# Graph steps and expert layer: groups of two batches in place of four

## What was changed

A group has two batches (`GB`) and there are eight groups; a half group (`q`, `p`) is two chunks of 128 rows from each of two batches. `s2` has right sides of 256 columns in place of 512, twice as many of them. `body(g)` handles the two batches of group g and the whole of the tail of group g - 1, except that the second choice, the positions and the scatters come one group later. The table has parts of 40, 8 and 23 tiles. `OLD`, the number of tiles that must have been put before the first results are read back, goes from 55 to 63, and the first of the 12 early sums from tile 61 to tile 68. The result ring has eight buffers. The scatters of the last group (16 in place of 32) are issued from tile 11 on, two in every third tile.

```diff
-GB = 4
+GB = 2
+NP = NC // 2
+QT = GB * NC // NP
...
-FIRST_SUM = 61
+FIRST_SUM = 68
...
-OLD = (2 * TOKENS // NG * (NG - 1) - STARTS[2] * SLOT + E * (SLOT - 1)) // SLOT + STARTS[2]
+OLD = (2 * TOKENS // NG * (NG - 2) - STARTS[1] * SLOT + E * (SLOT - 1)) // SLOT + STARTS[2]
 COLS = 2
-NY = 4
+NY = 8
...
@@ SyncE: what the first tiles wait for @@
-            for q in range(NC):
-                sp.wait_ge(moved(0, q), MOVED)
-                sp.wait_ge(moved(1, q), MOVED)
+            for g in (NG - 4, NG - 3):
+                for q in range(NP):
+                    sp.wait_ge(moved(g, q), moved_all(g))
             load_tiles(0, STARTS[1])
...
@@ GpSimd, before the tiles @@
-            for g in range(NG):
+            ln1_rstd(2, 0)
+            ln1_rstd(3, 1)
+            for g in range(1, NG):
                 if g > 1:
                     route(g - 2)
-                for j in range(GB):
-                    b = g * GB + j
-                    if g > 0 and j == 2:
-                        ln2_rstd(g - 1, 2)
-                        ln2_rstd(g - 1, 3)
-                    if g > 1:
-                        group_moves(g - 2, 4 * j, 4 * j + (4 if j == 2 else 2))
-                    ln1_rstd(b + 2, j % 2)
-                    if g > 1 and j != 2:
-                        group_moves(g - 2, 4 * j + 2, 4 * j + 4)
-                    if g > 0 and j == 1:
-                        ln2_rstd(g - 1, 0)
-                        ln2_rstd(g - 1, 1)
+                group_moves(g - 2, 0, 2)
+                if 2 * g + 2 < NB:
+                    ln1_rstd(2 * g + 2, 0)
+                group_moves(g - 2, 2, 3)
+                ln2_rstd(g - 1, 0)
+                group_moves(g - 2, 3, 4)
+                ln2_rstd(g - 1, 1)
+                group_moves(g - 2, 4, 7)
+                if 2 * g + 3 < NB:
+                    ln1_rstd(2 * g + 3, 1)
+                group_moves(g - 2, 7, 8)
             route(NG - 2)
-            group_moves(NG - 2, 0, 8)
...
@@ GpSimd, at the tiles @@
+            first_move = 11
...
             for t in range(NTILES):
-                if t < NC:
-                    ln2_rstd(NG - 1, t)
-                    group_moves(NG - 2, 8 + 2 * t, 10 + 2 * t)
+                if t == 0:
+                    group_moves(NG - 2, 0, 2)
+                elif t < 7:
+                    group_moves(NG - 2, t + 1, t + 2)
+                if 1 <= t <= NP:
+                    ln2_rstd(NG - 1, t - 1)
                 if t == first_move:
                     route(NG - 1)
-                if first_move <= t < first_move + 2 * len(moves16) and (t - first_move) % 3 < 2:
-                    n = (t - first_move) // 3 * 2 + (t - first_move) % 3
-                    if n < len(moves16):
-                        scatters(NG - 1, *moves16[n])
+                if t >= first_move and (t - first_move) % 3 == 0:
+                    n = (t - first_move) // 3
+                    group_moves(NG - 1, n, n + 1)
                 put_tile(t)
...
@@ VectorE @@
+            def body(g):
+                h, b0, b1 = g - 1, g * GB, g * GB + 1
+                if g > 1:
+                    second_choice(h - 1)
+                v_lo(b0, 0, 0)
+                if g > 1:
+                    gates(h - 1)
+                    place(h - 1)
+                u_all(h)
+                v_lo(b0, 0, 1)
+                next_lo(b1)
+                next_stats(b0 + 2)
+                x2_chunk(h, 0)
+                x2_chunk(h, 1)
+                bias_add(b0)
+                v_lo(b1, 1, 0)
+                next_lo(b1 + 1)
+                ln2_lo(h, 0)
+                v_lo(b1, 1, 1)
+                z_lo(b0, 0, (0, 1))
+                ln2_lo(h, 1)
+                z_lo(b0, 0, (2, 3))
+                bias_add(b1)
+                next_stats(b1 + 2)
+                if g < 3:
+                    weights(g)
+                if g == NG - 1:
+                    table_first()
+                z_lo(b1, 1, (0, 1, 2))
+                first_choice(h)
+                z_lo(b1, 1, (3,))
...
@@ VectorE, around the hidden part of tile 0 @@
+            gates(NG - 2)
+            place(NG - 2)
             hidden(0, 0)
+            u_all(NG - 1)
...
@@ TensorE @@
-            def s2(g, second, chunks=range(NC)):
-                shared = not (isinstance(g, int) and g == NG - 1)
+            def s2(g, second, pairs=range(NP)):
                 if second:
                     src = lambda h, k: U[:, h, k]
                 else:
                     src = lambda h, k: Z2[:, h, k].rearrange("p b d -> p (b d)")
                     pe.wait_ge(s("z_split"), NC * GB * (g + 1))
-                for i in chunks:
-                    if second:
-                        if i < 2:
-                            pe.wait_ge(s("u_full"), NC * g + i + (3 if shared else 1))
+                for p in pairs:
+                    bank = ps[:, 5 + p, :]
+                    for i in (2 * p, 2 * p + 1):
+                        if second:
+                            o = bank.rearrange("p (b k d) -> p k b d", b=GB, k=2)[:, i % 2]
                         else:
-                            pe.wait_ge(s("x2_steps"), NC * g + i - 1)
-                    elif i >= 2 and shared:
-                        pe.wait_ge(s("u_full"), NC * g + i - 1)
-                    for k in range(NC):
-                        if second and i == 0:
-                            pe.wait_ge(s("u_lo"), NC * g + k + 1)
-                        ins = passes(ps[:, 5 + i % 2 if second else u_bank(g, i), :], lambda h: B[:, 2, h, k, i * P:(i + 1) * P], lambda h: src(h, k),
-                                     k == 0, k == NC - 1)
+                            o = bank[:, i % 2 * GB * D:(i % 2 + 1) * GB * D]
+                        for k in range(NC):
+                            if second and i == 0:
+                                pe.wait_ge(s("u_lo"), NP * g + k // 2 + 1)
+                            ins = passes(o, lambda h: B[:, 2, h, k, i * P:(i + 1) * P], lambda h: src(h, k),
+                                         k == 0, k == NC - 1)
                     ins.then_inc(s("s2_done"), 1)
...
+            def body(g):
+                h, b0, b1 = g - 1, g * GB, g * GB + 1
+                xt(b0, 0)
+                vv(b0, 0, (0,))
+                if g > 1:
+                    prefix(h - 1)
+                s2(h, False)
+                vv(b0, 0, (1,))
+                s2(h, True)
+                xt(b1, 1)
+                vv(b1, 1)
+                zz(b0, 0)
+                rt(h, 0)
+                rt(h, 1)
+                if g == NG - 1:
+                    table(0)
+                zz(b1, 1, (0, 1, 2))
+                logits(h)
+                zz(b1, 1, (3,))
...
@@ TensorE, at the tiles @@
-                if t < NC:
-                    s2(NG - 1, True, (t,))
+                if 1 <= t <= NP:
+                    s2(NG - 1, True, (t - 1,))
...
             front(0, 0)
+            prefix(NG - 2)
+            s2(NG - 1, False)
             tiles_loop(pe, early, front, back, between)
```

More of the change, by code:

```diff
@@ L435, in _ @@
             sp.wait_ge(s("table"), 2)
-            for q in range(NC):
-                sp.wait_ge(moved(NG - 2, q), MOVED)
+            for q in range(NP):
+                sp.wait_ge(moved(NG - 2, q), moved_all(NG - 2))
             load_tiles(STARTS[1], STARTS[2])
             sp.wait_ge(s("table"), 3)
-            for q in range(NC):
-                sp.wait_ge(moved(NG - 1, q), MOVED)
+            for q in range(NP):
+                sp.wait_ge(moved(NG - 1, q), moved_all(NG - 1))
             sp.wait_ge(s("pad_st"), 16 + 16 * E)
@@ L518, in scatters @@
                     second_rows(g, q)
[L519 to L523, removed]
+                    pool.wait_ge(s("second_rows"), NP * g + q + 1)
+                scatter(g, k, range(q * QT + half * QT // 2, q * QT + (half + 1) * QT // 2))
@@ L525, in ln2_rstd @@
+            moves = [(q, k, half) for q in range(NP) for k in range(2) for half in range(2)]
             def ln2_rstd(g, q):
-                pool.wait_ge(s("var2"), NC * g + q + 1)
+                pool.wait_ge(s("var2"), NP * g + q + 1)
                 nc.gpsimd.tensor_tensor(rstd2[:, q], var2[:, q], mhalf[:], ALU.pow).then_inc(s("pow2"), 1)
-                pool.wait_ge(s("pow2"), NC * g + q + 1)
+                pool.wait_ge(s("pow2"), NP * g + q + 1)
                 nc.gpsimd.tensor_tensor(shift2[:, q], negm2[:, q], rstd2[:, q], ALU.mult).then_inc(s("rstd2"), 1)
@@ L531, in group_moves @@
             def group_moves(g, first, end):
-                for m in moves16[first:end]:
-                    scatters(g, *m)
+                if g >= 0:
+                    for m in moves[first:end]:
+                        scatters(g, *m)
             ln1_rstd(0, 0)
             ln1_rstd(1, 1)
-            for g in range(NG):
+            ln1_rstd(2, 0)
+            ln1_rstd(3, 1)
+            for g in range(1, NG):
                 if g > 1:
                     route(g - 2)
```

(285 more changed lines are left out.)

202 lines of the change are left out of this document (58 added, 144 removed).

## The program it belongs to

```python
# x [16, 512, 128], adj [512, 512]
def gnn(x0):                                  # x0 = layernorm(x)
    h = x0 @ fc_in_w.T + fc_in_b
    for _ in range(8):                        # Euler steps, dt = 1/8
        f = sigmoid(alpha) * 0.5 * (adj @ h - h) + h @ w_eff - h + x0
        h = h + dt * f
    return h
x = x + gnn(layernorm(x))
t = layernorm(x)                              # 8192 tokens, 128 wide
probs = softmax(t @ router_w.T)               # 8 experts, the best 2 per token
y = sum over the 2 chosen experts of gate_e * ((silu(t @ w1_e.T) * (t @ w3_e.T)) @ w2_e.T)   # hidden 341
x = x + y
```

## Where the time went without the edit

| | before |
|---|---|
| median of three executions | 679.2 us (677.33 to 680.03) |
| the profiled execution, its own time | 677.43 us |
| its span in the trace | 675.6 us |
| TensorE busy (PE) | 568.2 us, 84% |
| VectorE busy (DVE) | 403.2 us, 60% |
| ScalarE busy (ACT) | 347.5 us, 51% |
| GpSimd busy (POOL) | 330.2 us, 49% |
| scatters to `slots`, to `ybuf` | 128 and 142 |

### Its profile

One profiled execution on the slowest core, in us unless ns is written; L12 is line 12 of the kernel. 1 busy time (PEld: TensorE's weight loads), 2 busy tenths in 40 slices (PEclk: granted clock), 3 DMA queues, 4 the chain that ended last, 5 costly groups with the idle time before them and its releaser, 6 DMA issues.

```text
span 675.6 us, 14682 instructions
## 1 busy us (share of the span) xinstructions
PE 568.2 (84%) x4669; PEld 378.2 (56%) x4670; DVE 403.2 (60%) x1187; ACT 347.5 (51%) x763; POOL 330.2 (49%) x365
## 2 busy tenths in 40 slices
PE   3999979999999999999896686798987499998840
PEld 1445435445544554445464475687765388887730
DVE  4965564575757666675675359754543256655774
ACT  2343544458533744367245576666554267775650
POOL 2100010030074755558378753767777766664540
PEclk9898989999999999999998889999989799998975
DMA  7612300000010110101252233345333244579657
GB/s 226 217 54 84 117 26 1 1 0 1 1 48 22 34 34 30 35 13 45 57 98 55 63 63 61 75 98 111 89 78 84 65 93 101 82 213 190 167 184 234
DMA packets 81909, 54.89 MB, mean 81 GB/s; under 512 B 63861, under 2 KB 72565, under 8 KB 80426
## 3 DMA queue, kind: packets, MB, share of 16 engines
q1 hardware_dynamic: 73210, 35.82, 22.0%
q0 software_dynamic: 8640, 18.30, 9.2%
HBM read 22.31 MB, written 24.58 MB: 69 GB/s over the span
## 4 chain that ended last, share of the span: by engine, by line
PE 40%; DVE 19%; POOL 15%; ACT 10%; DMA 7%; issue 6%; SPq 1%; ACTq 0%; DVEq 0%; POOLq 0%
PE ps L1378 10%; PE ps L1380 10%; PE ps L1379 10%; POOL slots L505 8%; POOL ybuf L561 6%; PE ps L1646 3%; PE ps L1648 3%; PE ps L1647 3%; DMA B<-slots 2%; ACT XR L582 2%; ACT B L582 2%; DMA B<-ybuf 2%; ACT xn L592 1%; DVE B L1339 1%; DVE Z L903 1%
## 5 line engine op out<-in xcount | busy, mean ns | idle before, releaser
L561 POOL DMA_INDIRECT ybuf<-xn,B x142 | 144.9, 1020 | 85.4 <-ACT xn L781 55.2
L505 POOL DMA_INDIRECT slots<-pay,idx x128 | 130.8, 1022 | 73.0 <-DVE idx L1085 36.0
L1646 PE MATMUL ps<-B,W 128*128 128x256 f16 x426 | 121.8, 286 | 40.9 <-DVE stage L1321 20.0
L1648 PE MATMUL ps<-B,W 128*128 128x256 f16 x426 | 121.5, 285 | 0.0
L1647 PE MATMUL ps<-B,W 128*128 128x256 f16 x426 | 121.4, 285 | 0.0
L1339 DVE TENSOR_TENSOR B<-stage,B 128x768 f16<-128x768 f32 x55 | 52.8, 959 | 71.8 <-ACT B L582 68.1
L1378 PE MATMUL ps<-W,B 128*128 x426 | 81.6, 225 | 14.0 <-ACT xn L781 14.0
L494 POOL TENSOR_TENSOR rstd<-var,mhalf 128x4 f32<-128x4 f32 x18 | 21.4, 1191 | 139.0 <-DVE var L818 138.9
L1379 PE MATMUL ps<-W,B 128*128 x426 | 80.8, 225 | 0.0
L1380 PE MATMUL ps<-W,B 128*128 x426 | 80.2, 224 | 0.0
L582 ACT ACTIVATE B<-stage 128x768 f16<-128x768 f32 (+2 forms) x104 | 65.4, 656 | 25.3 <-DVE stage L1321 12.4
(11 more groups left out here) (241 smaller groups left out, 1262.2 us busy)
## 6 DMA issues: line engine op xcount, KB each, us to landing
Z<-ybuf SPq DMA_DIRECT2D x4, 1024.0 KB, 6.3
out_rows<-X SPq DMA_DIRECT2D x8, 512.0 KB
stage<-in_w_t SPq DMA_DIRECT2D x2, 1364.0 KB
ybuf<-xn,B POOLq DMA_INDIRECT x142
slots<-pay,idx POOLq DMA_INDIRECT x128, 2.5
U<-ybuf SPq DMA_DIRECT2D x2, 1024.0 KB, 7.2
B<-ybuf SPq DMA_DIRECT2D x2, 1024.0 KB, 12.2
B<-slots SPq DMA_TRANSPOSE x71
```

What stands on the lines that cost most here:

```text
L505: nc.gpsimd.indirect_dma_start(out=slots, out_offset=bass.IndirectOffsetOnAxis(ap=places[:, k, tt:tt + 1], axis=0), in_=rows[:, tt, :], in ...
L561: nc.gpsimd.indirect_dma_start(out=ybuf, out_offset=bass.IndirectOffsetOnAxis(ap=XS[:, u, a, 0:1], axis=0), in_=Y[:, u % NY, a, :], in_off ...
L1646: mm(o, hi, XTf[:, u, 0], start=True, stop=False)
L1648: ins = mm(o, lo, XTf[:, u, 0], start=False, stop=True)
```

## A guess before measuring

TensorE was taken to set the pace up to the tiles; in them it waited while GpSimd scattered. From 679 us, minus 30 in tiles, plus 12 in the graph part and 8 at the end, gave 669 us, 80% range 652 to 685.

## Measured

The edit saved 3.9% of the run time.

| | before | changed |
|---|---|---|
| median | 678.57 us (677.33 to 680.03) | 651.75 us (650.83 to 653.82) |
| span of the profiled execution | 675.6 us | 652.0 us |
| granted TensorE clock, mean | 0.946 | 0.948 |

The ratio is 0.9608, with a 95% interval from 0.9577 to 0.9639: 26.8 us faster.

The account below looks back on a forecast made before the run.

Parts of the forecast that it names:

- 30 us off the expert tiles: Expert tiles: two slow stretches mostly recovered, about as much again from other late scatters, shorter tail and wider ring; 30 us less.
- 12 us more in the graph part: Before the tiles: twice as many matmuls for the same columns, two batches to hide a tail in; 1.5 to 2 us a group.
- 8 us more at the end: After the last tile: nine sums left instead of two, 15 us or more, about half expected hidden; 8 us remain.
- GpSimd's load while the first 38 tiles run: Tiles: GpSimd scatters throughout, 15.4 to 15.7 us of each 20; sending 32 more scatters out before the tiles relieves it.
- the shorter tail: First tiles: a shorter tail, one of three sources together expected to give about as much again as the two slow stretches.
- the ring of four result buffers: Tiles: TensorE's 14.0 us of waits for results to leave their bank, read as caused by only four result buffers.
- a hole in TensorE's work: Tiles, 520 to 540 us: only 82 matmuls; the table's last part needs all 32 last-group scatters; 48 tiles would start before that group.
- most of 18 us: Tiles, 480 to 500 and 520 to 540 us: shortfall of 65 + 140 matmuls, 18 us, most expected back.
- 15 us for seven more sums: End: a sum about every 2.2 us on VectorE's chain, last results' load behind the tenth; seven sums later costs 15 us.
- half of the 15 us: End: half the added sum time expected hidden because tile loads no longer queue behind result readbacks; 8 us remain.

## Looking back

### Why the prediction was wrong

It forecast the right direction, and 10 us where 26.8 us were gained: 30 us off the expert tiles, 12 us more in the graph part, 8 us more at the end. Four points.

**The main cause of the gain is GpSimd's load while the first 38 tiles run, and that step was right.** A scatter holds GpSimd for 1.26 us in most places (0.96 us busy, 0.30 us to the next). Before, the first tiles shared GpSimd with 58 scatters of token rows that the last two groups still had to send; groups of two leave 32, so 26 were taken away, not 32 as the forecast had it. When the 32 were issued twice in the changed kernel, the time went from 651.75 to 679.32 us, with the kernel before at 677 to 679 us. That run put back 64, six more than the kernel before had, so its return to the old time is in part chance; by its own price, 27.6 us for 32, the 26 are worth 22 us, an estimate. The expert tiles as a whole took 37.2 us less: 29 us in the first 38 tiles, where the parts of the forecast's 30 us lie, and 8 us in the last 33. How the 7 us of the first 38 that are left over by that estimate divide among the shorter tail and the order of the work was not tested.

**The step that failed is the graph part.** The forecast counted 12 us, 1.5 to 2 us a group, for narrower products and a tail with half the batches to hide in. It cost 1.1 us. With the products cut to 256 columns in the kernel before, and nothing else, the time was 677.99 us against 678.6 us: the width is free within the measurement. In the traces a product of 512 columns follows the last by 0.215 us and one of 256 by 0.11 us, and the weight load of 98 ns fits behind either. The Trainium skill, on its page "TensorE: Matmul & The Clock Gate", in Part 1, gives as the distance of matmuls at full clock the columns over 2.4 GHz plus about 2.5 ns; by that, an estimate, 384 more matmuls cost 1 us. The traces agree, with 0.215 and 0.11 us. Nor did the tail of each group stall TensorE. This is what it waited for from 125 to 341 us (total us, times, longest), before:

```profile
PE ps L1378 <- DVE Z L970: 6.4, 7, 1.5
PE ps L1454 <- DVE Xh L828: 2.3, 3, 0.8
PE ps L1378 <- ACT XR L582: 1.3, 3, 0.4
PE ps L1546 <- DVE rows_t L1230: 0.2, 1, 0.2
```

and in the changed kernel:

```profile
PE ps L1388 <- DVE zb L972: 4.7, 6, 3.5
PE ps L1552 <- DVE rows_t L1227: 4.4, 1, 4.4
```

10.2 us against 9.1 us, and 7.9 of the 9.1 us are two waits that come once: 4.4 us for the first table, and 3.5 us while VectorE splits the last of the expert weights (149.29 to 152.78 us). Batches 8 to 11 take 71.0 us (from 193.7 to 264.7 us) where they took 73.4 us (181.5 to 255.0 us). Batches 4 to 7, which have the wait for the weights in them and a granted clock of 0.93 around it (133.9 to 158.2 us), take 76.1 us in place of 73.4. VectorE had 25.7 of 40 us busy before and 27.6 after, so there was room for the small steps of twice as many groups. The forecast argued from the number of steps, not from the idle time of the engine that runs them.

**Two causes inside the right step were misread.** The 14.0 us in which TensorE waited for results were put down to the ring of four result buffers. The ring was only where GpSimd's lateness showed: eight buffers alone, in the kernel before, left the time at 678.73 us and raised the waits for tile loads from 14.4 to 30.0 us, and four buffers put back in the changed kernel gave 650.14 us. And a hole in TensorE's work, 82 matmuls in 20 us, was put down to the last group's scatters, to be closed by letting 48 tiles start without them. Before, the chain does go through the last of them (issued at 530.3 us, landed at 534.0 us). With that gone, a hole came at tile 40 (81 matmuls from 500 to 520 us), behind eight stores of pad rows in SyncE's queue; with these moved behind the loads of tiles 40 to 47 it came at tile 48, and the time was 653.92 us. In the kernel before, where the same stores stood ahead of tile 24 and SyncE was several tiles ahead of TensorE, they made no hole. The forecast expected the closed hole to give most of 18 us. It was not closed, and the gain came all the same, from the tiles ahead of it: the 38th result was ready 190.4 us after the first expert matmul before, and 158.4 us after the change. So the 30 us of the forecast and the 29 us measured there agree partly by luck.

**The end cost 12.5 us behind the last tile, and gave 8 us back ahead of it.** Nine sums in place of two stand behind the last tile, at 2.15 us each: the chain has them one behind another to 636.7 us, and the last load behind the tenth. The forecast's 15 us for seven more sums was the right count: the load began 14.0 us later behind the last tile, and took 1.8 us less (8.43 in place of 10.26 us). It let half of the 15 us come back, because tile loads no longer stand behind readbacks of results. Behind the last tile that did not happen. But the last 33 tiles took 106.1 us in place of 114.2 us. The traces show two reasons. Before, one tile load was issued behind four readbacks of 1 MB and took 13.1 us to land (from 602.3 us), for which TensorE waited 2.8 us. And from 627 us on VectorE and ScalarE did a tile and a sum in turn, at 4.07 us a tile, where the changed kernel needs about 3.2 us; TensorE waited 5.5 us for results there. So the load had a small part in it, and most of what came back is the cost of the sums themselves, which the change moved to another place. Taken together the end cost 4.4 us, not 8. No run separates the two reasons.

### What to carry to other kernels

When several engines feed one pipeline, a wait names the place where the pipe is full, not the engine that is late: here a ring, tile loads and VectorE's steps were all waited for, and one load, GpSimd's 58 scatters of token rows at 1.26 us beside those of the results, was behind most of them. To test such a reading, give the suspected engine its old load back, counted in the trace so that it is neither more nor less, and see whether the whole gain goes; widening the place of the wait tells only where it moves to. Before charging a finer split with stalls, read the idle time of the engines that carry it, and the distance from one matmul to the next at both widths. Before moving a block of issues in a queue, look how far that queue is ahead of its consumer at the new place: ten microseconds of stores cost next to nothing ahead of tile 24, and a hole of 11 us ahead of tiles 40 and 48. And work that is moved behind the last tile is paid there, but what it cost at its old place comes off.

### What the runs showed of the hardware that was not expected

- A matmul of 256 columns at full clock follows the last after 0.11 us, one of 512 after 0.215 us: splitting 512 columns in two, 384 matmuls more, cost 2.4 us in the trace and nothing clear in the time, though the profile gives each matmul 0.27 and 0.38 us from start to end.
- A store of SyncE whose address comes from a register took about 1.3 us of its queue (eight stores of pad rows, 496.9 to 507.3 us), and the tile load behind them was issued only when they were through. They made a wait of 11.2 us for TensorE where SyncE had no lead, and none to speak of (1.7 us for tile loads from 440 to 470 us) where it had one.
- A scatter from GpSimd held it for 1.26 us, and 32 more of them cost the kernel 27.6 us.
- After the hole TensorE ran the first matmuls at half clock: 0.21 us for 256 columns at 511.95 us, the granted clock 0.66 in that stretch of 20 us, as against 1.00 in the stretches around it. The Trainium skill, on the page "TensorE: Matmul & The Clock Gate", in Part 1, says that the clock is gated by how busy the array has been; the traces agree, and part of what waits cost in the tiles is this, 13.4 us of busy time less for the same 2556 expert matmuls once the waits were fewer.
